# Projecting the first k and q from unsplit operands, chunk by chunk, in an attention and ternary feed-forward layer

### What does this kernel compute?

```python
def attn(x):
    q, k, v = split_heads(x @ Wq.T), split_heads(x @ Wk.T), split_heads(x @ Wv.T)
    q = q * cos + rotate_half(q) * sin
    k = k * cos + rotate_half(k) * sin
    qf, kf = elu(q) + 1, elu(k) + 1          # k, v repeated 4 times
    def step((state, z), (q_s, k_s, v_s)):
        state = state + k_s[..., :, None] * v_s[..., None, :]
        z = z + k_s
        return (state, z), einsum(q_s, state) / (q_s . z + 1e-6)
    return scan(step) @ Wo.T

def ffn(x):                                   # w1q, w3q, w2q: round(w / s) clipped to -1, 0, 1, times s = mean |w|
    return (silu(x @ w1q.T) * (x @ w3q.T)) @ w2q.T

x = layernorm(x + attn(x))
x = layernorm(x + ffn(x))
```

### Which lines change?

Units 0 and 1 (k and the first q) are projected as raw fp32 matmuls, each of the two chunks for itself, and the work up to the features goes chunk by chunk; the load of k's weight is cut in two, and the order of loads changes. Both first chunks of v are projected ahead of slot 0, unit 3 moves into slot 0 and unit 4 into slot 2. The low parts of K, Q0 and of Wo pieces 7, 8 and 9 go from VectorE to GpSimd, which makes 7, 8 and 9 in slots 2, 3 and 4. The comparison bytes of the ternary weights lie in buffers of x that are free by then, with two of the comparisons and one ternary step in other slots, and the last down projection has a PSUM bank of its own. Ten warm-up matmuls stand at the start in place of 14.

```diff
-WARM_UP = 14
+WARM_UP = 10
...
-        below = sb("below", [P, N1], mybir.dt.uint8)
-        below_tail = sb("below_tail", [P, DM], mybir.dt.uint8)
...
+        bytes_at = [a.bitcast(mybir.dt.uint8) for a in (xt[0][:, :, :].rearrange("p k t -> p (k t)"),
+                                                        raw[:, res_at + 2 * DM:2 * PIECE],
+                                                        xt[1][:, :, :].rearrange("p k t -> p (k t)"))]
+        below_of = [a[:, 0:n] for a, n in zip(bytes_at, (N1, N1, N2))]
...
-        y2_ps = ps[:, 2, :].rearrange("p (s d) -> p s d", s=2)
+        y2_ps = [ps[:, 3 if b == PAIRS - 1 else 2, :].rearrange("p (s d) -> p s d", s=2) for b in range(PAIRS)]
...
+        def chunk_ps(u, c):
+            return ps[:, 6 * u + c, :].rearrange("p (r t) -> p r t", r=REP)
...
-        HIGH = [K, K, Q0, Q0, Q1, Q2, Q3, 6, V, 7, 8, 9]
-        BY_POOL = [Q1, Q2, Q3]
-        BY_DVE = [K, K, Q0, Q0, 6, 7, V, 8, 9]
+        HIGH = [K, Q0, Q1, Q2, Q3, 6, 7, 8, V, 9]
+        BY_POOL = [K, Q0, Q1, Q2, Q3, 7, 8, 9]
+        BY_DVE = [6, V]
...
             load_xt(0)
-            load_piece(K)
-            load_piece(Q0)
+            for k in range(KT):
+                sp.dma_start(raw_piece(K)[:, k, :], wk_t[k * P:(k + 1) * P, :]).then_inc(s_k[k], 16)
             load_cs(0)
-            for i in (Q1, Q2, Q3, V):
+            for i in (Q0, Q1, V, Q2):
                 load_piece(i)
             sp.dma_start(const[:, :], tables[:, 0:2 * P]).then_inc(s_const, 16)
+            load_piece(Q3)
             load_piece(6)
...
+            def project_raw(u):
+                pe.wait_ge(s_xt[0], 16)
+                if u:
+                    loaded(pe, Q0)
+                for c in range(2):
+                    for k in range(KT):
+                        if u == 0 and c == 0:
+                            pe.wait_ge(s_k[k], 16)
+                        for h in range(REP):
+
+                            last = nc.tensor.matmul(chunk_ps(u, c)[:, h, :],
+                                                    raw_piece(PIECE_OF_UNIT[u])[:, k, h * P:(h + 1) * P],
+                                                    xt[0][:, k, chunk_of(c)], start=(k == 0 and h == 0),
+                                                    stop=k == KT - 1, skip_group_check=True)
+                    last.then_inc(p_u if c else p_u0[u], 1)
...
                 if n == 0:
                     pe.wait_ge(v_ql, 1)
+                    pe.wait_ge(a_kh0, 1)
                     pe.wait_ge(v_kl, 1)
+
+                    pe.wait_ge(a_v, 2)
...
-                if j == 0 and b:
+                if j == 0 and b == PAIRS - 1:
+                    pe.wait_ge(v_xl, PAIRS)
+                elif j == 0 and b:
                     pe.wait_ge(f_r, b)
...
                         turn_k(1, ps[:, 7, :])
-                        project_v_raw(1)
-                elif j == 1:
+                        project(3, 0)
+                        project(3, 1)
+                elif j == 1 and pair:
                     project(unit(pair, 4), 0)
                     project(unit(pair, 4), 1)
...
                     else:
+                        project(4, 0)
+                        project(4, 1)
                         project_v_raw(2)
...
-            for u in (0, 1, 2):
-                project(u, 0)
-                project(u, 1)
+            project_raw(0)
+            project_raw(1)
             project_v_raw(0)
-            project(3, 0)
-            project(3, 1)
+            project_v_raw(1)
+            project(2, 0)
+            project(2, 1)
...
             split_x(0)
-            for i in (K, Q0):
-                split_weight(i, 0)
-                split_weight(i, 1)
+            split_weight(K)
+            split_weight(Q0)
+            first_exps(0, 0)
             split_weight(Q1)
+            first_q_swap(0)
+            first_k_high(0)
+            first_exps(0, 1)
+            first_q_swap(1)
+            first_exps(1, 0)
+            copy_v(0)
+            q_high(0)
             split_weight(Q2)
-            swap_halves(1)
-            exps(0)
-            split_weight(Q3)
-            k_high(0)
-            exps(1)
-            swap_first(2)
-            q_high(0)
-            swap_second(2)
-            copy_v(0)
+            copy_v(1)
+            first_exps(1, 1)
+            swap_halves(2)
+            first_k_high(1)
             q_high(1)
-            swap_halves(3)
             copy_k(0, at_ps)
             copy_k(1, ps[:, 7, :])
+            split_weight(Q3)
             exps(2)
...
+            def first_k_times_sin(c):
+                if c:
+                    dve.wait_ge(p_u, 1)
+                else:
+                    dve.wait_ge(p_u0[0], 1)
+                    dve.wait_ge(s_cs[0], 16)
+                cols = chunk_of(c)
+                for to, of in ((slice(0, HALF), slice(HALF, P)), (slice(HALF, P), slice(0, HALF))):
+                    last = nc.vector.tensor_tensor(by_sin[0][to, :, cols], chunk_ps(0, c)[of, :, :],
+                                                   table(0, 1)[to, :, cols], ALU.mult)
+                last.then_inc(v_sin, 1)
...
+                if n == 2:
+                    split_attn(0)
                 if n:
                     normalise(n - 1)
-                if n >= 2:
+                if n > 2:
                     split_attn(n - 2)
                 mask(n)
...
                     if pair:
                         make_x1(pair - 1)
-                    else:
-                        split_weight(7)
...
                         times_cos(nxt + 2)
-                    if pair == 0:
-                        split_weight(8)
...
                         rotated(nxt + 2)
-                    if pair == 0:
-                        split_weight(9)
...
             split_x(0)
-            for i in (K, Q0):
-                split_weight(i, 0)
-                split_weight(i, 1)
-            first_times_sin()
-            times_cos(0)
-            rotated(0)
-            times_cos(1)
-            feature(0)
-            rotated(1)
-            first_k_low()
-            feature(1)
+            first_k_times_sin(0)
+            first_times_cos(0, 0)
+            first_rotated(0, 0)
+            first_k_times_sin(1)
+            first_feature(0, 0)
+            first_times_cos(0, 1)
+            first_rotated(0, 1)
+            first_times_cos(1, 0)
+            first_k_low(0)
+            first_rotated(1, 0)
+            first_feature(0, 1)
+            first_times_cos(1, 1)
+            first_feature(1, 0)
             first_q_low()
+            first_rotated(1, 1)
+            first_feature(1, 1)
             times_cos(2)
+            first_k_low(1)
...
                 if n + 1 < SLOTS:
                     q_low(n + 1)
-                if j == 0:
+                if n == 0:
+                    split_weight(Q3)
+                if (n == 1) if pair == 0 else (j == 0):
                     times_sin(unit(pair, 3))
-                if j == 1:
+                if (n == 2) if pair == 0 else (j == 1):
                     times_sin(unit(pair, 4))
+                if n == 2:
+                    split_weight(7)
                 if j == 3 and more:
                     times_sin(nxt)
+                if n == 3:
+                    split_weight(8)
                 if j == 4 and more:
                     times_sin(nxt + 1)
+                if n == 4:
+                    split_weight(9)
...
+            split_weight(K)
+            split_weight(Q0)
+            first_q_times_sin(0)
             split_weight(Q1)
-            times_sin(1)
+            first_q_times_sin(1)
             split_weight(Q2)
-            split_weight(Q3)
             times_sin(2)
```

More of the change, by code:

```diff
@@ L141, in unit_ps, with v_ps @@
             return ps[:, b:b + 2, :].rearrange("p a (r t) -> p (a r) t", r=2)
+        def v_ps(chunk):
+            return score_ps if chunk == 1 else misc_ps
         def attn_parts(n):
@@ L162, in build @@
         s_x = sem("x_loaded")
+        s_k = [sem(f"first_weight_half_loaded{i}") for i in range(KT)]
         s_w = [sem(f"weight_slot_loaded{i}") for i in range(7)]
@@ L168, in build @@
         p_v = sem("v_projected")
+        p_u0 = [sem(f"first_chunk_projected{u}") for u in range(2)]
         p_kn = sem("k_natural_ready")
@@ L182, in build @@
         a_ex = sem("exp_ready")
+        a_sh0 = sem("first_q_chunk_swapped")
+        a_ex0 = [sem(f"first_chunk_exp_ready{u}") for u in range(2)]
+        a_kh0 = sem("first_k_chunk_high_split")
         a_qh = sem("q_high_split")
@@ L198, in build @@
         v_sin = sem("first_unit_times_sin")
+        v_cos0 = [sem(f"first_chunk_times_cos{u}") for u in range(2)]
+        v_ro0 = [sem(f"first_chunk_rotated{u}") for u in range(2)]
+        v_qf0 = [sem(f"first_chunk_feature_ready{u}") for u in range(2)]
         v_cos = sem("unit_times_cos")
@@ L230, in build @@
         g_sin = sem("unit_times_sin")
+        g_sin0 = sem("first_q_chunk_times_sin")
```

(157 more changed lines are left out.)

60 lines of the change are left out of this document (19 added, 41 removed).

### What did one profiled run look like?

One profiled execution on the slowest core, in us unless ns is written; L12 is line 12 of the kernel. 1 busy time (PEld: TensorE's weight loads), 2 busy tenths in 40 slices (PEclk: granted clock), 3 DMA queues, 4 the chain that ended last, 5 costly groups with the idle time before them and its releaser, 6 DMA issues.

```text
span 293.7 us, 5342 instructions
## 1 busy us (share of the span) xinstructions
PE 264.1 (90%) x2032; PEld 250.8 (85%) x2032; DVE 228.4 (78%) x403; ACT 151.3 (52%) x224; POOL 133.7 (46%) x93
## 2 busy tenths in 40 slices
PE   7978969991999999999999999869999999998971
PEld 7866849990999989989999999859989999997960
DVE  3798795997396796998868599996879867557873
ACT  4588935735254655554834453714464454432742
POOL 0389543436417335439445345460645345112552
PEclk9999999997799999999999999988999999999996
DMA  6947011000046010000000000000000000100002
GB/s 225 370 156 252 16 38 37 3 0 0 2 146 177 0 36 2 1 2 0 2 1 2 0 3 0 3 0 0 2 0 2 0 2 0 39 0 2 25 11 71
DMA packets 9016, 11.99 MB, mean 41 GB/s; under 512 B 502, under 2 KB 6432, under 8 KB 8992
## 3 DMA queue, kind: packets, MB, share of 16 engines
q1 hardware_dynamic: 8992, 11.67, 12.1%
HBM read 10.61 MB, written 1.05 MB: 40 GB/s over the span
## 4 chain that ended last, share of the span: by engine, by line
PE 55%; DVE 15%; ACT 5%; issue 4%; POOL 1%; POOLq 0%; DVEq 0%; ACTq 0%
PE ps L495 13%; PE ps L374 9%; PE ps L461 7%; PE ps L463 6%; PE ps L531 5%; PE ps L442 4%; PE ps L480 3%; PE ps L547 2%; ACT by_sin L652 2%; DVE by_cos L924 2%; PE ps L405 2%; DVE at_lo L976 2%; DVE by_cos L916 2%; PE ps L467 1%; DVE qf L935 1%
## 5 line engine op out<-in xcount | busy, mean ns | idle before, releaser
L1279 POOL TENSOR_TENSOR q_lo<-qf,q_hi 128x512 fp32r<-128x512 f32 x31 | 46.9, 1514 | 72.0 <-ACT q_hi L652 71.9
L1274 POOL TENSOR_TENSOR by_sin<-by_sin,cos_sin 128x1024 f32<-128x1024 f32 x19 | 47.3, 2488 | 27.8 <-ACT by_sin L652 27.6
L495 PE MATMUL ps<-wo_hi,at_lo 128*128 128x256 f32 x124 | 36.9, 297 | 14.7 <-DVE at_lo L976 8.0
L652 ACT ACTIVATE at_hi<-ps 128x512 fp32r<-128x512 f32 x31 | 18.6, 599 | 60.3 <-PE ps L480 60.3
L374 PE MATMUL ps<-xc_lo,w_hi 128*128 128x256 f32 x160 | 45.6, 285 | 3.6 <-POOL w_lo L1267 2.2
L652 ACT ACTIVATE by_sin<-ps 64x1024 f32<-64x1024 f32 x38 | 38.8, 1021 | 17.1 <-PE ps L374 16.6
L374 PE MATMUL ps<-xc_hi,w_hi 128*128 128x256 f32 x160 | 45.2, 282 | 0.0
L374 PE MATMUL ps<-xc_hi,w_lo 128*128 128x256 f32 x160 | 45.2, 282 | 0.0
L463 PE MATMUL ps<-state,qf 128*128 128x129 f32 x224 | 43.3, 275 | 0.0
L495 PEld LDWEIGHTS ps<-wo_hi,at_lo 128*128 128x128 f32 x124 | 24.5, 198 | 17.1 <-DVE at_lo L976 9.8
L916 DVE TENSOR_TENSOR by_cos<-ps,cos_sin 128x1024 f32<-128x1024 f32 x18 | 22.0, 1220 | 19.8 <-ACT by_sin L652 19.7
(11 more groups left out here) (130 smaller groups left out, 660.7 us busy)
## 6 DMA issues: line engine op xcount, KB each, us to landing
raw_ffn<-wo_t SPq DMA_DIRECT2D x4, 512.0 KB, 4.8
raw_ffn<-wq_t SPq DMA_DIRECT2D x3, 512.0 KB, 8.2
raw_ffn<-w_t SPq DMA_DIRECT2D x2, 682.0 KB, 4.9
xt<-x_t SPq DMA_DIRECT2D x4, 256.0 KB, 5.8
cos_sin<-tables SPq DMA_DIRECT2D x4, 256.0 KB, 4.7
x_all<-x_seq SPq DMA_DIRECT2D x1, 1024.0 KB, 6.4
out<-x_all SPq DMA_DIRECT2D x8, 128.0 KB, 1.7
raw_ffn<-w_t SPq DMA_DIRECT2D x1, 570.0 KB
```

The source lines that it names most:

```text
L495: last = nc.tensor.matmul(y_ps[:, c, :], ap[:, h * P:(h + 1) * P], wp[:, hh, :], start=(hh == 0 and m == 0 and c == 0), stop=(hh == HEADS ...
L652: return nc.scalar.activation(out_ap, in_ap, ACT.Copy)
L1274: nc.gpsimd.tensor_tensor(by_sin[u % 2][:, :, :], by_sin[u % 2][:, :, :], sin, ALU.mult).then_inc(g_sin, 1)
L1279: nc.gpsimd.tensor_tensor(q_lo[n % 2][:, :, :], qf[(GROUPS * pair + g) % 2][:, :, c * P:(c + 1) * P], q_hi[n % 2][:, :, :].bitcast(F32), A ...
```

### What were the times without the change?

| | |
|---|---|
| time, median of 3 runs | 296.89 us (296.62 to 297.74) |
| the profiled execution: time, span of its records | 295.49 us, 293.7 us |
| TensorE matmul busy | 264.1 us, 90% |
| VectorE busy | 228.4 us, 78% |
| ScalarE busy | 151.3 us, 52% |
| GpSimd busy | 133.7 us, 46% |
| mean granted TensorE clock | 0.974 of full speed |
| share of the chain of waits | PE 55%, DVE 15%, ACT 5% |

### What did the forecast say?

The prediction took TensorE, 90% busy, to bound the kernel. Its terms, -7.2 - 4.0 - 0.7 + 1.5 = -10.4 us, gave 286.5 us from 296.9, range 282.5 to 291.

### What happened to the run time?

The kernel now needs 4.9% less time.

The kernel after takes 282.28 us (median of 4 runs, 282.08 to 282.85), the kernel before 296.75 us beside it: a ratio of 0.951, 95% interval 0.948 to 0.954. That is 14.5 us less, outside the forecast range of 282.5 to 291 by 0.2 us and 4 us beyond the forecast of 286.5.

What follows compares the result with a forecast made beforehand.

Steps and rivals of the forecast that it cites:

- the new start: k and q unsplit at the start: first scores earlier by 3.4 us, with later gains and losses, -4.0 us in all.
- The wait for the Wo piece: Output projection of slot 4 waiting for weight piece 8's low half, 67 to 74 us; splitting earlier on GpSimd gives -7.2 us.
- the hole: TensorE's largest idle stretch, 6.74 us at 67 to 74 us; slower clock behind it cost about 1.2 us more.
- a cosine product: VectorE work ending at 71.2 us that the next projection must still wait for; gives back 0.7 us.
- the tail: Second bank for the last down projection removes most of a 1.3 us wait: -0.7 us.
- The raw products: k and q unsplit, 32 matmuls beginning near 5.5 us and waiting for no split: 7.0 us against 5.8.
- the first scores: Start of the kernel: first scores near 20 us instead of 24.4, counted as -3.4 us.
- the mask: Slot 1 then has no projection to cover its mask, which gives back about 2 us.
- GpSimd's price: Five more GpSimd splits at 2.7 to 2.9 us each slow VectorE and delay some q_lo: +1.5 us.

### Why the forecast had the direction and one large part right, and the size wrong

**The main causes.** Two separate parts of the change make nearly all of the gain. GpSimd's earlier splits of three Wo pieces take away a 6.74 us wait of TensorE and the low clock behind it: slot 6 fell from 14.10 to 7.25 us, and with these splits alone the kernel took 290.4 us against 296.5. The comparison of w2, moved from slot 22 to slot 18, and the first ternary step, moved from slot 21 to slot 22, take 5.4 us from slots 22 and 23: with this part alone the kernel took 291.1 us against 296.5, and with both steps put back into their old slots of the finished kernel it took 3.8 us more in these slots of the trace and 4.9 in the medians (287.2 against 282.3, on two chips). The PSUM bank of the last down projection adds 1.5 us, and the new start for k, q and v 1.3 to 1.5 us in the medians.

**The wait for the Wo piece: right, with two smaller parts off.** The forecast gave 7.2 us: the hole of 6.7 and 1.2 for its clock, less 0.7 that a cosine product would hold back. Slot 6 gained 6.85. The hole went, and TensorE's matmul time in the slot fell by 1.6 us (7.36 to 5.76) as the mean granted clock rose from 0.76 to 1.00; but 1.49 us were held back, and by the low part of the attention output. That these two misses partly cancel is luck.

**The step that failed: a part of the change was left out of the sum.** The forecast had no term for the comparison bytes and the steps moved with them, and so counted 5.4 us as nothing. Before, VectorE was the engine that slots 22 and 23 hung on: TensorE stood 1.12 us in slot 22 and 2.66 us in slot 23 for the low part of the attention output, which VectorE made behind the ternary step of 1.62 us and behind the two comparisons of 1.85 and 2.47 us, and the granted clock was 0.84 in slot 23. In slot 18 the same two comparisons take 1.14 us. Slot 22 gained 1.4 us and slot 23 4.0, of which 1.6 is matmul time that the lower clock had cost: with both steps put back, the waits came back whole (1.12 and 2.67 us) and slot 23 lost 2.4 us, at a clock of 1.00. The two moves were not run apart, so that the first belongs to the ternary step and the second to the comparisons is read from the order of VectorE's work. The wait was to be seen in the trace of before: from 80 us on TensorE waited 5.3 us for the low part of the attention output (1.5 after). The forecast took only the 1.3 us of the tail from there. It put most of TensorE's idle time into the first 80 us; 14.9 us of 29.6 lie there, which is half. That the time lies only 0.2 us outside the range is partly luck: what was left out was in part made up by the new start, for which too much was counted.

**The new start: mis-sized.** Forecast: 4.0 us. Measured: the scores of slot 7 come at 73.01 us, and at 72.92 in the same kernel with k, q and v projected as before (the old start); in the medians the new start is worth 1.25 us (282.28 against 283.53, on two chips) or 1.46 (280.28 against 281.74 on one chip, both without the Wo splits). The raw products began at 5.48 us, as forecast, but kept TensorE for 8.2 us rather than 7.0; unit 2 waited 1.46 us for GpSimd's split of its weight, behind two splits that nobody needed yet; the first scores came at 21.57, not 20; and slots 0 and 1, with less to do, waited for the mask twice (2.3 us in all), where the forecast had allowed 2. Against the same kernel with the old start, TensorE is idle for 8.1 us rather than 8.9 up to slot 6, and works for 57.6 us rather than 56.8, so the traces show no gain. They understate it: the execution traced with the old start took 0.7 us less than its median, the one with the new start 0.6 more. What the medians show fits the granted clock: the old start has a 2.6 us wait in slot 2, behind which the clock fell in three of five traces and made the slot up to 1.6 us longer. That the whole of the difference is this clock is argued, not shown.

**GpSimd's price: somewhat low.** Forecast 1.5 us for five splits; without the three of Wo alone the kernel after took 280.3 us, 2.0 less (on two chips), and its scores of slot 7 came 2.1 us earlier. The price is paid on VectorE: without these splits TensorE's waits for VectorE's low part of the attention output and cosine products, 1.5 and 1.2 us in the first 80 us, shrank to nothing and 0.4. Timeline of the kernel after, first GpSimd, then VectorE, in slots 4 and 5:

```profile
53.12 2.42 POOL L1363 TENSOR_TENSOR wo_lo<-raw_ffn,wo_hi 128x1024 fp32r<-128x1024 f32 x1
...
55.54 2.22 POOL L1386 TENSOR_TENSOR q_lo<-qf,q_hi 128x512 fp32r<-128x512 f32 x1
```

```profile
54.45 2.17 DVE L980 SCALAR_TENSOR_TENSOR qf<-qf,by_cos 128x1024 f32<-128x1024 f32 x1
56.55 2.29 DVE L969 SCALAR_TENSOR_TENSOR by_cos<-by_cos,by_sin 128x1024 f32<-128x1024 f32 x1
58.76 1.21 DVE L962 TENSOR_TENSOR by_cos<-ps,cos_sin 128x1024 f32<-128x1024 f32 x1
```

The two operations with both inputs in SBUF take 2.17 and 2.29 us beside GpSimd, and 1.22 where they start while it is idle; the cosine product, with one input in PSUM, keeps its 1.21. Up to slot 6, from the kernel before to the kernel after, the rotation sums went from 7.1 to 9.7 us for five and the four features that read SBUF from 5.3 to 7.5: 4.8 us in all, about as much as the splits that left VectorE there had taken, and its busy time did not change. The Trainium skill, "SBUF — State Buffer", section "Who interferes with whom", says that a VectorE instruction with two SBUF inputs contends with a GpSimd instruction that reads SBUF, and that the one which comes second waits; the lines above agree: each of the two operations ends 1.08 us behind the GpSimd instruction that was running when it began. The comparisons, which read one tensor, took 4.24 us beside GpSimd's work in slot 22, too, against 1.14 in slot 18.

**The tail: right in kind, low in size.** Forecast 0.7; the stretch from the scores of slot 31 to the end is 38.4 to 38.5 us in the five traces with the bank of its own and 40.0 in the three without.

**What stays open.** The two traces differ by 12.6 us and the medians by 14.5. The profiled execution of the kernel before (295.49 us) had a mean granted clock of 0.974; its executions with 0.968 to 0.970 took 296.5 to 298.0. So the trace of before is one of its quicker executions; which stretch made the others slower is not in a trace of that kernel. A candidate is slot 2: with the comparisons moved alone, where the first slots are the same, it took 9.58 us at a mean clock of 0.82, against 8.24 at 1.00. No run took GpSimd's split of k away from the comparisons in slot 22, so that this split is what stretched them is read from the times alone. Nor was the new start run without the low parts of K and Q0 on GpSimd, which stand ahead of the split that unit 2 waited for.

### What carries over to other kernels?

Go through the bottleneck engine's waits of the whole span, and price every part of a change at the slot that it leaves, however small it looks: a compare of 256 columns cost 2.5 us where it stood. When work goes from VectorE to GpSimd, count what it does to the VectorE instructions that read two SBUF operands beside it; ones with an input in PSUM were untouched. Before counting an earlier start in full, see whether the slots that follow still have work to cover their waits: here it brought 1.3 to 1.5 us of 4.

### What did the runs show of the hardware that was not expected?

VectorE's comparison of 112 x 256 fp32 values to bytes took 0.35 us in slot 18 and 2.47 us beside a GpSimd split of 2.95 us, ending 0.16 us behind it. The fall of the granted clock behind a 2.6 us wait of TensorE was not the same in every execution: in traces of kernels with the same first slots, slot 2 ran at 1.00 or at a mean of 0.82 to 0.83, and behind a wait of 2.66 or 2.67 us slot 23 ran at 0.84 in the trace of the kernel before and at 1.00 in the finished kernel with the comparisons put back.
